# Which engine empties the transposes' PSUM banks: two in turn, or ScalarE alone

## The edit

Both calls of the transposition helper drop the argument by which ScalarE evicted the even groups and VectorE the odd ones. By the helper's default, ScalarE now evicts all eight groups of a tile, with its `activation` copy of 128 x 512, in both places.

```diff
         a_evac_counts[ti] = emit_transpose_tile(xt_stage[:, :], dvf,
-                                                src_waits=[(s_apply, c_ap)],
-                                                evac_eng="alt")
+                                                src_waits=[(s_apply, c_ap)])
...
         ln2t_counts[t] = emit_transpose_tile(proj[:, t, :], dvf,
-                                             src_waits=[(s_apply, c_ap2)],
-                                             evac_eng="alt")
+                                             src_waits=[(s_apply, c_ap2)])
```

## What the kernel has to compute

```python
# attention: Q = x @ Wq.T (32 heads of 128), one shared K and V head,
# rotary embedding, windows of 512 tokens, out @ Wo.T
x = x + _layernorm(_L0_attn_ref(_layernorm(x), Wq, Wk, Wv, Wo))
# ffn: x @ base_W.T + LoRA of the top 2 of 8 experts by a softmax router
x = x + _layernorm(_L0_ffn_ref(_layernorm(x), base_W, router_W, lora_A, lora_B))
```

## The kernel as it stood

| what | value |
|---|---|
| median of 3 runs | 2697.08 us (2695.03 to 2787.76) |
| the profiled execution, its own time | 2699.99 us |
| its span on core 0, the slowest | 2698.4 us |
| spans of the eight cores | 2670.4 to 2698.4 us |
| PE busy | 1979.9 us, 73% |
| DVE busy | 633.0 us, 23% |
| ACT busy | 619.5 us, 23% |
| chain that ended last: PE, DVE, ACT, DMA | 67%, 9%, 6%, 6% |

### Profiler output for the unedited kernel

One profiled execution on the slowest core, in us unless ns is written; L12 is line 12 of the kernel. 1 busy time (PEld: TensorE's weight loads), 2 busy tenths in 40 slices (PEclk: granted clock), 3 DMA queues, 4 the chain that ended last, 5 costly groups with the idle time before them and its releaser, 6 DMA issues.

```text
span 2698.4 us, 50139 instructions; the slowest of 8 cores (2670.4 to 2698.4 us)
## 1 busy us (share of the span) xinstructions
PE 1979.9 (73%) x20000; PEld 1697.6 (63%) x20000; DVE 633.0 (23%) x1736; ACT 619.5 (23%) x1079; POOL 136.0 (5%) x194
## 2 busy tenths in 40 slices
PE   1225799999997787787899999921222799999910
PEld 0114799999976565565788888821121688888810
DVE  3442122222223433334100000044442000000055
ACT  2332011111134545444111111133222011111122
POOL 1000000000000000000000000001112000000000
PEclk9999999999987868878799999955555899999955
DMA  9730156555650000000375665512212645646445
GB/s 200 167 114 13 33 66 82 74 64 70 84 67 2 2 2 2 2 2 2 18 91 67 78 81 66 76 47 62 51 43 44 85 65 77 86 65 79 67 140 218
DMA packets 228593, 179.02 MB, mean 66 GB/s; under 512 B 18960, under 2 KB 222736, under 8 KB 222736
## 3 DMA queue, kind: packets, MB, share of 16 engines
q0 software_dynamic: 217568, 113.35, 34.0%
q1 hardware_dynamic: 10800, 62.45, 6.5%
HBM read 263.97 MB, written 25.17 MB: 107 GB/s over the span
## 4 chain that ended last, share of the span: by engine, by line
PE 67%; DVE 9%; issue 9%; ACT 6%; DMA 6%; POOL 1%; DVEq 1%; SPq 0%; ACTq 0%; POOLq 0%
PE ps_all L673 17%; PE ps_all L828 17%; PE ps_all L458 16%; PE ps_all L560 7%; DVE bn L265 4%; PE ps_all L297 2%; DMA x1re<-x_scratch 2%; PE ps_all L508 2%; DMA xre<-x_ext 2%; ACT sig L522 2%; ACT xt_stage L284 2%; PE ps_all L626 1%; DVE bl L596 1%; PE ps_all L699 1%; DMA brider<-b_all 1%
## 5 line engine op out<-in xcount | busy, mean ns | idle before, releaser
L828 PE MATMUL ps_all<-slab,ln2T 128*128 128x256 bf16 x4096 | 463.7, 273 | 28.9 <-DMA brider<-b_all 28.9
L458 PE MATMUL ps_all<-slab,ln1T_own 128*128 128x256 bf16 x4096 | 470.2, 273 | 0.8 <-ACT krT L384 0.8
L673 PE MATMUL ps_all<-slab,attn_T 128*128 128x256 bf16 x4096 | 450.2, 274 | 1.1 <-ACT attn_T L634 1.1
L828 PEld LDWEIGHTS ps_all<-slab,ln2T 128*128 128x128 bf16 x4096 | 402.0, 98 | 76.6 <-issue 29.0
L673 PEld LDWEIGHTS ps_all<-slab,attn_T 128*128 128x128 bf16 x4096 | 402.1, 98 | 49.1 <-issue 1.2
L458 PEld LDWEIGHTS ps_all<-slab,ln1T_own 128*128 128x128 bf16 x4096 | 396.6, 98 | 45.5 <-issue 0.9
L522 ACT ACTIVATE sig<-ps_all,kbias_s 128x512 bf16<-128x512 f32 x384 | 225.8, 721 | 243.5 <-PE ps_all L508 243.3
L560 PE MATMUL ps_all<-v_sb,sig 128*128 128x128 bf16 x2048 | 238.5, 245 | 44.5 <-DVE bl L596 39.7
L560 PEld LDWEIGHTS ps_all<-v_sb,sig 128*128 128x128 bf16 x2048 | 225.6, 125 | 56.3 <-issue 56.1
L570 PE MATMUL ps_all<-onesc,sig 128*128 128x1 bf16 x2048 | 233.3, 190 | 0.0
L297 PE MATMUL ps_all<-identB,proj 128*128 128x128 bf16 x256 | 32.9, 293 | 233.5 <-ACT ln2T L307 210.4
(11 more groups left out here) (93 smaller groups left out, 1552.4 us busy)
## 6 DMA issues: line engine op xcount, KB each, us to landing
slab<-wqT POOLq DMA_DIRECT2D x16, 2048.0 KB, 18.7
slab<-woT POOLq DMA_DIRECT2D x16, 2048.0 KB, 18.4
slab<-baseT POOLq DMA_DIRECT2D x16, 2048.0 KB, 14.6
xstage<-x_ext SPq DMA_DIRECT2D x12, 2048.0 KB, 12.6
out<-outstage SPq DMA_DIRECT2D x8, 2048.0 KB, 8.3
xre<-x_ext POOLq DMA_DIRECT2D x8, 1024.0 KB, 7.9
x_scratch<-x1b SPq DMA_DIRECT2D x8, 1024.0 KB, 3.9
x1re<-x_scratch SPq DMA_DIRECT2D x8, 1024.0 KB, 9.9
```

What stands on the lines that cost most here:

```text
L458: return e.matmul(reg, ln1T_own[:, d, t * 128:(t + 1) * 128], slabs[par][:, d, :], start=(d == 0), stop=(d == 31))
L673: return e.matmul(reg, attn_T[:, d, t * 128:(t + 1) * 128], slabs[par][:, d, :], start=(d == 0), stop=(d == 31))
L828: return e.matmul(reg, ln2T[:, d, t * 128:(t + 1) * 128], slabs[par][:, d, :], start=(d == 0), stop=False)
```

## Timing with the edit

New time over old: 0.9789, so faster.

| | before | after |
|---|---|---|
| median of the timed runs | 2702.41 us (10 runs) | 2646.71 us (9 runs) |
| ratio, 95% interval | | 0.9789 (0.9771 to 0.9806) |
| span of the profiled execution, slowest core | 2698.4 us | 2646.4 us |

The ratio is worth about 57 us (0.0211 x 2700), with 52 to 62 us as its interval. In some executions of every kernel here one die ran at a lower clock for part of the time; the ratios leave those out, the medians keep them.

A forecast was written before the change was run, and what follows sets the result against it. Each first-stage tile was taken as a serial chain, bound by neither TensorE nor DMA. Early periods some 10 us, later ones 34, second place zero: 44 us less, 2653 us, range 2636 to 2672.

The forecast's parts named there:

- the first stage: Layer norm and transposition of twelve tiles: period falls to 11.8 us, saving 63 us over eleven periods before loads withhold part.
- ScalarE would take all evictions at no cost: In layer norm and transposition, a second 0.60 us eviction fits ScalarE's idle 0.93 us, within the same 1.53 us.
- A period of 11.8 us from apply to apply: Layer norm and transposition, per tile: 10.7 us from apply to last eviction plus about 1.1 us for small steps.
- The loads of x: Until about 105 us they share the DMA engines with the first weight slabs, one landing after 18.1 us, withholding gain.
- the five early periods: Early tiles of layer norm and transposition, with loads of x slowed by weight slabs: expected to give only some 10 us.
- The six later periods: Later tiles of layer norm and transposition: expected to give 6 x 5.7 = 34 us.
- The second place: Before the last projection: gaps of 0.93 us take the extra evictions and VectorE's next work waits for the router; zero gain.
- The strongest way to the other side: Before the last projection, four more 0.60 us evictions lengthen each of eight tiles, adding 19 us; with loads holding throughout, 2716 us.
- The chance of 0.22 for a gain of over 2%: Whole kernel: chance 0.22 of faster by over 2%, against 0.75 within 2% and 0.03 slower by over 2%.

## Review

### Why the prediction was right, and where its sum was low

**The main cause is the order of VectorE's queue in the first stage.** Each tile was a chain: statistics on VectorE, apply on ScalarE (the pass that normalizes), transposes on TensorE, evictions of the banks. With the odd evictions on VectorE, the next tile's statistics stood behind them in the queue although their data had landed: statistics that started at 150.48 us had a load that was issued at 126.1 us and landed 10.3 us later. With ScalarE evicting alone, they run during the apply and the transposes, and a tile takes 11.36 us where it took 17.46. With ScalarE still evicting everything, but the statistics made to wait for the last eviction, the kernel took 2689.7 us (ratio 0.9966) instead of 2646.71 (0.9789), and a tile 17.32 us: 48 of the 57 us went with the overlap. The Trainium skill, page "PSUM — Partial Sum Buffer", section "Engine vs sequencer instructions", says that "ScalarE/VectorE/GpSimdE queues are strict FIFO". The trace agrees: before the change the statistics start at 150.48 us, as VectorE's eviction begun at 149.87 ends (0.69 us), and the profile names no wait in front of them.

**That ScalarE would take all evictions at no cost** held. It was argued from its idle 0.93 us between evictions of 0.60 us. After the change a pair takes 1.09 us and ScalarE still waits 0.44 us for TensorE, so the pair of banks turns in the same 1.53 us that ScalarE's bank took before, while VectorE's had taken 1.63. Two engines in turn had bought no time, since the round of a bank (transposes, eviction, and the handing over between them) set the pace.

**A period of 11.8 us from apply to apply** was expected; it is 11.36 us where the load has landed. The last eviction ends 10.5 us after the apply's start, not 10.7, and the small steps to the next apply took 0.85 us, not 1.1.

**The loads of x hold part of the gain back**, as forecast, but the term was mis-sized: the prediction gave the five early periods "only some 10 us", and they gave 16.8 (87.5 us before, 70.7 after). It took the 18.1 us of one load, longer than the old period of 17.46, as the pace of the early tiles. But two loads overlap, one in each buffer. After the change a load issued at about 40.4 us landed after 18.4 us and one issued at about 51.6 us after 18.1 us: two loads in 29.3 us, 14.6 each. Part of this the slabs paid: the two landed after 76.1 us, as a mean over the cores, against 67.8 before (84.9 and 64.3 on this core). The six later periods gave 34.3 us (105.1 before, 70.8 after), as the 34 forecast, and that was partly luck: each of them became some 0.4 us shorter than forecast, but a load held the first of them for 2.6 us. With the slabs held back until x had landed, a load took 7.9 us, the periods were 11.4 us (one 11.7), and the last apply came 125.2 instead of 141.5 us after the first: it is the slabs that slowed the loads. The Trainium skill, page "DMA: Bandwidth & Descriptors", section "Queues, rings and completion order", says that a DMA engine takes turns between the queues that have work. The landings, 18.1 us beside the slabs and 7.9 without, fit that, and would fit other ways of sharing too.

**The second place was counted as zero.** By the times it cannot be told from zero: with it alone changed the ratio is 0.9996 (0.9966 to 1.0025), with the first stage alone changed 0.9794 against 0.9789 for both. In the traces the stretch to the last projection takes 334 us on average where ScalarE evicts alone and 338 where two engines do, with single cores overlapping. The prediction's reason, that VectorE's next work there waits for the router anyway, missed that VectorE's first eviction of the last tile itself stood in the queue behind the router's gates of the tile before: from that tile's first router matmul to the last tile's it was 14.6 us, and 12.4 with ScalarE alone.

**The strongest way to the other side**, four more evictions on ScalarE lengthening each of eight tiles before the last projection by 2.4 us, did not come: the extra evictions went into ScalarE's waits for TensorE there too.

So the forecast of 44 us less was low by 13 us of 57. Some 7 us are the early periods, some 4 us probably the second place, and about 2.4 us lie between the last apply and Q (75.0 us before, 72.6 after, as means), a term that the sum did not have. Most of it is K and V: 57.8 to 58.0 us on every core of both kernels whose first stage evicts with two engines, and 56.1 to 56.5 wherever it evicts on ScalarE alone, except on two cores of one execution, at a granted clock of 0.81 there. In the program TensorE waits in front of each tile's K on one counter for each engine that evicted it, so on one fewer now, and its idle time there fell from 3.2 to 1.7 us in all. That fits, but no run put this wait back alone, so the cause stays open. The chance of 0.22 for a gain of over 2% was low for the same reason; the measured interval, 1.9 to 2.3%, lies across that line.

### What to carry to other kernels

Ask what stands next in the queue of an engine that evicts, not how busy it is: taking turns between two engines saved nothing here, where the banks' round set the pace, and it chained the next tile's statistics to this tile's last eviction. The sign in the rows is an operation that names no wait, starts right behind an eviction on the same engine, and has data that landed long before (14 us here, on an engine that was 23% busy). Whether two engines in turn do as well once the program lists the next tile's statistics ahead of the evictions was not run. And when a chain gets shorter, look at once at the loads that feed it: here eleven of twelve tiles turned to waiting for theirs, and moving a transfer that nobody needed yet was worth some 16 us more.

### What the runs showed of the hardware

- The copy of a 128 x 512 PSUM bank to bf16 took 0.60 us on ScalarE and 0.69 us on VectorE, and a bank turned in 1.53 us under ScalarE, whether it evicted one bank of the two or both, and in 1.63 under VectorE.
- Before the change the 2 MB loads of x hardly overlapped, and the four issued beside the slabs between 38 and 94 us landed after 14.6 to 20.7 us (18.1 in the earlier trace rows); after it, two overlapping ones took 29.3 us together, and one without slabs took 7.9 us. From 40 to 80 us the loads of x moved 5.1 MB after the change against 4.5 before, and the weights' queue 2.8 MB against 3.0, as means over the cores: with two loads in flight x got a larger share. Which rule sets that share no run here tells.
- The Trainium skill, page "TensorEngine Tiling (Array Packing)", section "PSUM Bottleneck", advises ScalarE and VectorE together for emptying PSUM where evacuation is the bottleneck. Here ScalarE alone still waited 0.44 us for TensorE in each round of 1.53 us, so a second engine had nothing to add, and the measurement decided for one.
